# A top-8 mixture of experts: 48 of 64 experts scatter their results to rows of their own instead of adding them into tables

**Trace summary.** One profiled execution on the slowest core, in us unless ns is written; L12 is line 12 of the kernel. 1 busy time (PEld: TensorE's weight loads), 2 busy tenths in 40 slices (PEclk: granted clock), 3 DMA queues, 4 the chain that ended last, 5 costly groups with the idle time before them and its releaser, 6 DMA issues.

```text
span 421.7 us, 7917 instructions
## 1 busy us (share of the span) xinstructions
PE 299.7 (71%) x2088; PEld 199.0 (47%) x2110; DVE 231.3 (55%) x639; ACT 215.5 (51%) x485; POOL 234.7 (56%) x223
## 2 busy tenths in 40 slices
PE   4539598997899858889897400196979999998200
PEld 1325344654456535446544200195768677777100
DVE  4459956789786395886781230053444444444306
ACT  2457779897888828988883020033333333333100
POOL 6673611064237872277027757347778888888730
PEclk9999879999999968999998555599899999999755
DMA  7999999950035200033003287499999999996787
GB/s 210 357 352 332 210 196 207 383 205 2 0 98 207 99 0 0 0 112 125 18 2 123 92 272 265 131 333 245 232 245 183 151 160 155 164 154 75 152 191 244
DMA packets 58764, 70.47 MB, mean 167 GB/s; under 512 B 5598, under 2 KB 56556, under 8 KB 58736
## 3 DMA queue, kind: packets, MB, share of 16 engines
q1 hardware_dynamic: 46448, 52.64, 43.2%
q0 software_dynamic: 12288, 17.49, 22.8%
HBM read 36.25 MB, written 35.39 MB: 170 GB/s over the span
## 4 chain that ended last, share of the span: by engine, by line
PE 23%; DMA 22%; issue 19%; DVE 15%; POOL 10%; ACT 6%; another core or an unknown queue 1%; SPq 1%; POOLq 1%; DVEq 1%; ACTq 0%
DMA acc<-ye,xe 19%; POOL slots L1332 7%; DVE nmax L968 6%; PE psO L596 5%; PE psST L583 4%; PE psS L563 3%; PE psT L555 2%; PE psO L606 2%; POOL acc L1373 2%; ACT ye L884 2%; DMA fin<-acc 1%; PE psX L508 1%; ACT probs L771 1%; PE psST L692 1%
## 5 line engine op out<-in xcount | busy, mean ns | idle before, releaser
L1373 POOL DMA_INDIRECT acc<-ye,xe x64 | 101.6, 1587 | 35.4 <-ACT ye L884 21.5
L968 DVE TENSOR_REDUCE nmax<-psS 128x2 f32<-128x512 f32 x128 | 83.5, 683 | 20.3 <-PE psS L563 12.5
L771 ACT ACTIVATE probs<-psST 128x512 f32<-128x512 f32 x128 | 70.7, 600 | 10.8 <-PE psST L583 9.8
L884 ACT ACTIVATE ye<-psT,xe 128x256 f32<-128x256 f32 x64 | 30.3, 473 | 76.1 <-DMA acc<-ye,xe 56.5
L1332 POOL DMA_INDIRECT slots<-rows,idx x48 | 47.4, 987 | 20.4 <-issue 16.0
L692 PE MATMUL psST<-wgu,xeT 128*128 (+1 forms) x256 | 54.2, 335 | 0.1
L1190 DVE TENSOR_TENSOR hsb<-psST,sg 128x96 f32<-128x96 f32 x64 | 16.5, 257 | 64.7 <-ACT sg L875 64.5
L583 PE MATMUL psST<-qm,kT 128*128 128x256 bf16 x256 | 46.6, 283 | 7.4 <-DVE nmax L968 4.9
L685 PE MATMUL psS<-identf,xe 128*128 128x128 f32 x128 | 26.0, 287 | 27.2 <-DMA xe<-slots 27.2
L563 PE MATMUL psS<-kT,qT 128*128 128x512 bf16 x106 | 38.4, 396 | 8.6 <-DVE nmax L968 7.9
L704 PE MATMUL psT<-wd,hT 96*128 (+1 forms) x128 | 42.7, 415 | 0.7 <-ACT ye L884 0.7
(11 more groups left out here) (165 smaller groups left out, 485.3 us busy)
## 6 DMA issues: line engine op xcount, KB each, us to landing
slots<-zrow SPq DMA_DIRECT2D x1, 10368.0 KB, 36.3
xe<-slots SPq DMA_DIRECT2D x64, 162.0 KB, 3.8
wgu<-in_L_ffn_gate_up_proj SPq DMA_DIRECT2D x24, 384.0 KB, 5.5
wd<-in_L_ffn_down_proj SPq DMA_DIRECT2D x4, 1536.0 KB, 25.5
acc<-zrow SPq DMA_DIRECT2D x4, 1152.0 KB, 14.0
fin<-acc SPq DMA_DIRECT2D x16, 256.0 KB, 5.0
wgu<-in_L_ffn_gate_up_proj SPq DMA_DIRECT2D x2, 1536.0 KB, 10.1
acc<-ye,xe POOLq DMA_INDIRECT x64, 4.9
```

The lines of the kernel that those rows point to most:

```text
L771: act.activation(probs[:, g % 2, j * 2 * N:(j + 1) * 2 * N], psST[j % 2][:], ACT.Exp, scale=SCALE).then_inc(exp_done, 1)
L884: act.activation(ye[:, r % ACCS, :], bank_y[r % 2][:, 0:D], ACT.Copy, scale=xe[:, r, bass.ds(D + e, 1)]).then_inc(ye_ready, 1)
L968: dve.tensor_reduce(nmax[:, g % 2, t, 2 * ct:2 * ct + 2], psS[t][:].rearrange("p (h k) -> p h k", h=2), AX.X, ALU.max, negate=True).then_i ...
L1373: pool.indirect_dma_start(out=acc[a], out_offset=bass.IndirectOffsetOnAxis(ap=xe[:, r, ID:ID + 1].bitcast(U32), axis=0), in_=ye[:, r % ACC ...
```

**Old kernel.**

| what | value |
|---|---|
| time, median of three | 422.0 us |
| span of the profiled execution | 421.7 us |
| PE / DVE / ACT / POOL busy | 71% / 55% / 51% / 56% |
| additions | about 279 us; the DMA of the last ones ends at 403.67 us in the chain |
| landing of an addition `acc<-ye,xe` (x64), median | 4.9 us |
| `nmax` on VectorE, 128x512 float32 (L968), mean | 683 ns |
| DMA `acc<-ye,xe`, share of the chain that ended last | 19% |
| fill of `slots` / of one `acc` | 10368 KB in 36.3 us / 1152 KB in 14.0 us |
| DMA queues: hardware / software | 52.64 MB, 43.2% / 17.49 MB, 22.8% of 16 engines' span |

**Computes.**

```python
x = x + tanh(g_xattn) * attention(layernorm(x), ctx, pos, Wq, Wkv, Wout, bout)
t = layernorm(x).reshape(-1, H)
probs = softmax(t @ router_weight.T)
topw, topi = top_k(probs, 8);  topw = topw / sum(topw)
flat_e = topi.reshape(-1)
pos = rank of the pair (token, expert) among the pairs of that expert
xe = zeros((E, C, H)).at[flat_e, pos].set(repeat(t, 8), mode='drop')
g, u = split(einsum('ech,ehf->ecf', xe, gate_up_proj))
ye = einsum('eci,eih->ech', silu(g) * u, down_proj)
y_flat = where(pos < C, ye[flat_e, pos], 0)
y = sum(y_flat.reshape(-1, 8, H) * topw[..., None], axis=1)
return x + tanh(g_ffn) * y
```

**Change tried.** Experts 0 to 47 scatter their weighted rows, without accumulation, to rows of their own in a new DRAM tensor `terms`: token times 8 plus the rank of the expert among the token's chosen ones; places that hold no token go to spare rows. `terms` is filled with zeros first. Only experts 48 to 63 accumulate, on four tables in turn. There are eight buffers `ye`. A row of `slots` grows from 324 to 384 words, since it holds a destination for every expert; VectorE works these out in `name_terms`. When the 48 scatters have landed, `terms` is read back in eight pieces of 1 MB, and VectorE sums eight terms a token in half tiles, ten of the sixteen between the steps of the last experts. The tables are read once their four additions are done, the last in four pieces. The fills of `terms` and `acc` are issued later than the fill of `acc` was.

```diff
-FINAL = 7
+SUMMED = 16
...
-    ROW = D + E + 4
+    ROW = D + 2 * E
     ID = D + E
+    SPARE = YES * P
...
+    terms = nc.dram_tensor("terms", [SPARE + T * TOPK, D], F32, kind="Internal").ap()
     acc = [nc.dram_tensor(f"acc{a}", [T + P, D], F32, kind="Internal").ap() for a in range(ACCS)]
+    PUT = E - SUMMED
+    termf = terms[SPARE:SPARE + T * TOPK, :].rearrange("(t p k) d -> p t (k d)", p=P, k=TOPK)
...
-        ye = sb("ye", [P, ACCS, D], F32)
+        ye = sb("ye", [P, YES, D], F32)
...
-        fin = [at(f"fin{a}", [P, NT, D], F32, arena + a * NT * D * 4) for a in range(ACCS)]
+        fin = at("fin", [P, NT, TOPK * D], F32, gu_base)
+        facc = [at(f"facc{a}", [P, NT, D], F32, arena + a * NT * D * 4) for a in range(ACCS)]
+        total = at("total", [P, NT, D], F32, arena + ACCS * NT * D * 4)
...
-        def acc_of(e):
-
-            return e % ACCS if e < E - FINAL else 1 + (e - E + FINAL) % (ACCS - 1)
-
-        def additions(a, e):
-
-            return sum(acc_of(x) == a for x in range(e))
-
-
-        by_end = sorted(range(ACCS), key=lambda a: max(e for e in range(E) if acc_of(e) == a))
...
             sp.wait_ge(slots_filled, 16)
+            for t in range(NT):
+                sp.dma_start(termf[:, t, :].rearrange("p (k d) -> p k d", d=D),
+                             zrow[:, 0:D].unsqueeze(1).to_broadcast([P, TOPK, D])).then_inc(terms_filled, 16)
+            for a in range(ACCS):
+                sp.dma_start(acc[a].rearrange("(t p) d -> p t d", p=P),
+                             zrow[:, 0:D].unsqueeze(1).to_broadcast([P, NT + 1, D])).then_inc(acc_filled, 16)
+            sp.wait_ge(terms_filled, 16 * NT)
...
-                sp.wait_ge(acc_done[r % ACCS], 16 * ((RING // ACCS) * (it - 1) + r // ACCS + 1))
+                sp.wait_ge(term_out[r % YES], 16 * ((RING // YES) * (it - 1) + r // YES + 1))
...
-            for n, a in enumerate(by_end):
-                sp.wait_ge(acc_done[a], 16 * additions(a, E))
-                for b in range(B):
-                    sp.dma_start(fin[a][:, b * TB:(b + 1) * TB, :],
-                                 acc[a].rearrange("(t p) d -> p t d", p=P)[:, b * TB:(b + 1) * TB, :]
-                                 ).then_inc(fin_in[n] if n < ACCS - 1 else fin_last_in[b], 16)
-            for b in range(B):
-                sp.wait_ge(out_ready, b + 1)
-                sp.dma_start(of[:, b * TB:(b + 1) * TB, :], xall[:, b * TB:(b + 1) * TB, :]).then_inc(out_done, 16)
-            sp.wait_ge(out_done, 16 * B)
+            for i in range(YES):
+                sp.wait_ge(term_out[i], 16 * (PUT // YES))
+            for t in range(NT):
+                sp.dma_start(fin[:, t, :], termf[:, t, :]).then_inc(fin_in[t], 16)
+            for a in range(ACCS):
+                sp.wait_ge(acc_done[a], 16 * (SUMMED // ACCS))
+                there = acc[a].rearrange("(t p) d -> p t d", p=P)
+                if a < ACCS - 1:
+                    sp.dma_start(facc[a][:], there[:, 0:NT, :]).then_inc(facc_in[a], 16)
+                else:
+                    for i in range(NT // 2):
+                        sp.dma_start(facc[a][:, 2 * i:2 * i + 2, :], there[:, 2 * i:2 * i + 2, :]).then_inc(facc_last_in[i], 16)
+            for i in range(NT // 2):
+                sp.wait_ge(out_ready, i + 1)
+                sp.dma_start(of[:, 2 * i:2 * i + 2, :], xall[:, 2 * i:2 * i + 2, :]).then_inc(out_done, 16)
+            sp.wait_ge(out_done, 16 * (NT // 2))
...
-                if isinstance(e, int) and e >= ACCS:
-                    act.wait_ge(acc_done[acc_of(e - ACCS)], 16 * additions(acc_of(e - ACCS), e - ACCS + 1))
+                if isinstance(e, int) and e >= PUT + YES:
+                    act.wait_ge(acc_done[(e - YES) % ACCS], 16 * ((e - YES - PUT) // ACCS + 1))
                 else:
-                    need(act, acc_done[r % ACCS], 16 * ((RING // ACCS) * rounds + r // ACCS))
-                act.activation(ye[:, r % ACCS, :], bank_y[r % 2][:, 0:D], ACT.Copy,
+                    need(act, term_out[r % YES], 16 * ((RING // YES) * rounds + r // YES))
+                act.activation(ye[:, r % YES, :], bank_y[r % 2][:, 0:D], ACT.Copy,
                                scale=xe[:, r, bass.ds(D + e, 1)]).then_inc(ye_ready, 1)
...
+            def name_terms(region, b, part):
+
+                if part == 0:
+                    hold(dve, chosen_ready, b)
+                    for t in range(TB):
+                        last = dve.tensor_tensor_scan(cut[:, t, :], chosen[:, t, :], chosen[:, t, :], 0.0,
+                                                      ALU.add, ALU.max)
+                    last.then_inc(nth_ready, 1)
+                else:
+                    dve.wait_ge(firsts, 1)
+                    hold(dve, nth_ready, b)
+                    for t in range(TB):
+                        dve.tensor_scalar(rows_of(region)[:, t, ID + PUT:ROW].bitcast(I32), chosen[:, t, PUT:E], 0.0,
+                                          token[:, bass.ds((b - 1) * TB + t, 1)], ALU.mult, ALU.add)
+                        last = dve.tensor_scalar(rows_of(region)[:, t, ID:ID + PUT].bitcast(I32), cut[:, t, 0:PUT],
+                                                 first_term[:, bass.ds((b - 1) * TB + t, 1)], None, ALU.add)
+                    last.then_inc(ids_ready, 1)
...
-                      7: ([], ["p0"], ["w0", "p1"], ["p2"], ["p3", "p4"])}
+                      7: (["i0"], ["p0"], ["w0", "p1"], ["p2", "i1"], ["p3", "p4"])}
...
+            for part in range(2):
+                name_terms("tail", B, part)
...
+            def add_terms(t, half):
+
+                part = slice(half * (D // 2), (half + 1) * (D // 2))
+                if half == 0:
+                    dve.wait_ge(fin_in[t], 16)
+                    need(dve, fin_links, 2 * t - 1)
+                    if t > 0:
+                        dve.scalar_tensor_tensor(xall[:, t - 1, :], total[:, t - 1, :], gates[:, 3:4], xall[:, t - 1, :],
+                                                 ALU.mult, ALU.add).then_inc(fin_links, 1)
+                last = dve.tensor_reduce(total[:, t, part], fin[:, t, :].rearrange("p (k d) -> p d k", d=D)[:, part, :],
+                                         AX.X, ALU.add)
+                if half:
+                    last.then_inc(fin_links, 1)
+
+            halves = [(t, h) for t in range(NT) for h in range(2)]
             for s in range(LOOPS * RING + 3, E + 1):
                 estep(s, s)
-
-
-            for n, a in enumerate(by_end[:-1]):
-                dve.wait_ge(fin_in[n], 16 * B)
-                need(dve, fin_links, n)
-                dve.scalar_tensor_tensor(xall[:], fin[a][:], gates[:, 3:4], xall[:], ALU.mult,
-                                         ALU.add).then_inc(fin_links, 1)
-
-            for b in range(B):
-                mine = xall[:, b * TB:(b + 1) * TB, :]
-                dve.wait_ge(fin_last_in[b], 16)
-                dve.wait_ge(fin_links, ACCS - 1)
-                dve.scalar_tensor_tensor(mine, fin[by_end[-1]][:, b * TB:(b + 1) * TB, :], gates[:, 3:4], mine,
+                if s > E - 10:
+                    add_terms(*halves.pop(0))
+            for t, h in halves:
+                add_terms(t, h)
+            dve.wait_ge(fin_links, 2 * NT - 1)
+            dve.scalar_tensor_tensor(xall[:, NT - 1, :], total[:, NT - 1, :], gates[:, 3:4], xall[:, NT - 1, :],
+                                     ALU.mult, ALU.add).then_inc(fin_links, 1)
+            for a in range(ACCS - 1):
+                dve.wait_ge(facc_in[a], 16)
+                dve.wait_ge(fin_links, 2 * NT + a)
+                dve.scalar_tensor_tensor(xall[:], facc[a][:], gates[:, 3:4], xall[:], ALU.mult, ALU.add).then_inc(fin_links, 1)
+            for i in range(NT // 2):
+                two = slice(2 * i, 2 * i + 2)
+                dve.wait_ge(facc_last_in[i], 16)
+                dve.wait_ge(fin_links, 2 * NT + ACCS - 1)
+                dve.scalar_tensor_tensor(xall[:, two, :], facc[ACCS - 1][:, two, :], gates[:, 3:4], xall[:, two, :],
                                          ALU.mult, ALU.add).then_inc(out_ready, 1)
...
-            pool.iota(zrow[:, ID:ID + 1].bitcast(I32), [[0, 1]], base=T, channel_multiplier=1).then_inc(zrow_ready, 1)
+            pool.iota(zrow[:, ID:ID + PUT].bitcast(I32), [[0, PUT // YES], [P, YES]], base=0, channel_multiplier=1)
+            pool.iota(zrow[:, ID + PUT:ROW].bitcast(I32), [[0, SUMMED]], base=T, channel_multiplier=1).then_inc(zrow_ready, 1)
...
-            def add_rows(e, r, rounds):
-                a = acc_of(e) if isinstance(e, int) else r % ACCS
-                pool.wait_ge(ye_ready, e + 1)
-
-                hold(pool, acc_done[a], 16 * (additions(a, e) if isinstance(e, int) else
-                                              (RING // ACCS) * rounds + r // ACCS))
-                pool.indirect_dma_start(out=acc[a],
-                                        out_offset=bass.IndirectOffsetOnAxis(ap=xe[:, r, ID:ID + 1].bitcast(U32), axis=0),
```

(82 more changed lines are left out.)

**Estimate beforehand.** Result buffers and GpSimd set the old pace; with plain scatters TensorE, at 1.65 us an expert, would pace the first 48. Sum: 422 - 13 + 2 + 5 - 4 = 412 us, range 403 to 423.

**Outcome.** New time over old: 0.984, so faster.

The changed kernel took 415.5 us (median; 415.15 to 416.25) against 422.5 us for the kernel before, measured again beside it (four executions of each): ratio 0.984, 95% interval 0.980 to 0.988. It is faster by 1.6%. The profiled execution took 414.0 us against 421.7 us.

The account below looks back on a forecast made before the run.

Parts of the forecast that it names:

- first 48 experts: Stretch of the first 48 additions, from 279 to about 372 us: 93 us become 79 us at TensorE's 1.65 us each; 13 us less.
- routing: Larger records and the term names cost VectorE a little, some of it in the routing tail: 2 us more.
- last 16 additions: Last 16 experts, adding on four tables beside 8.4 MB of term reads: about 2.3 us an addition, 37 against 32 us; 5 us more.
- end after the last addition: Kernel's end, 18 us before: table reads spread out and four smaller last pieces; 4 us less.
- the half sums fit beside the additions: In the last 16 experts, VectorE's 16 half sums, about 1.2 us each, fit beside additions taking 37 us.
- The rival: Transfers bound the end: 14.7 MB from about 362 us at 230 GB/s, 64 us, ending at 430 us; slower by over 1%: 0.14.

**Why the prediction was right in its sum, with its terms mis-sized.**

The forecast was 412 us, faster; the kernel took 415.5 us (422.5 us before, ratio 0.984, interval 0.980 to 0.988). Three of the four terms had the right sign, but all four sizes were off, and the errors nearly cancel. That the sum came out so close is luck:

| term | forecast, us | measured, us |
|---|---|---|
| first 48 experts | -13 | -23.4 |
| routing | +2 | +3.6 |
| last 16 additions | +5 | +10.8 |
| end after the last addition | -4 | +1.2 |
| in all | -10 | -7.7 |

**The main cause of the gain: plain scatters on GpSimd.** The forecast said that GpSimd's instruction would fall from 1587 to about 987 ns and that TensorE would then set the pace. It fell to 972 ns, and TensorE was busy without a break from 310 to 340 us. With the 48 scatters made to accumulate again, and their rows and eight buffers kept, GpSimd's instruction was 1.55 us, the pace 1.86 us an expert instead of 1.42, and the kernel took 436.6 us instead of 415.5 us. So the plain scatter is worth 21 us; rows of their own and eight buffers alone gave 2.5 us of the 23.4 us. That run changes two things at once, GpSimd's time and the accumulation in the transfers, and the transfer engines were full in it (a share of 1.06 from 310 to 340 us, against 0.83 with the plain scatters). That GpSimd was the limit is read from its trace, where it issued with a gap of 0.30 us only, and from the last additions of the kernel with little read back and small half sums: there too GpSimd took 1.55 us and 0.30 us, 1.86 us an addition, with the transfer engines at a share of 0.64 from 370 to 380 us.

**Mis-sized: the gain of the first 48 experts, forecast 13 us, measured 23.4 us.** The pace of TensorE was taken as 1.65 us an expert, with 0.66 us for the two down multiplications. That was no steady value: undisturbed they take 0.43 us, and the pace is 1.42 us, which is 48 x 0.23 = 11 us. The step chosen began at 332.05 us, right behind a wait of TensorE for VectorE; what lengthens the two multiplications there was not isolated. The kernel before has the steady pace too, for three steps without a wait:

```profile
316.01 0.60 PE L704 MATMUL psT<-wd,hT 96*128 x2
...
317.44 0.60 PE L704 MATMUL psT<-wd,hT 96*128 x2
...
318.86 0.60 PE L704 MATMUL psT<-wd,hT 96*128 x2
```

They are 1.43 and 1.42 us apart.

**Mis-sized: the loss of the last 16, forecast 5 us, measured 10.8 us.** That they would get worse, since 8.4 MB of terms are read beside the additions, was right. The forecast had 2.3 us an addition, from six additions in the 15 us from 275 to 290 us in the kernel before. But the first of the six was issued at 279.28 us and the last at 289.77 us:

```profile
279.28 1.60 POOL L1373 DMA_INDIRECT acc<-ye,xe  x1 [11.17 <-ACT ye L884]
...
289.77 1.56 POOL L1373 DMA_INDIRECT acc<-ye,xe  x1 [0.30 <-issue]
```

That is 2.1 us a step, so this stretch did not show what the reads would cost. From the fifth issue to the thirteenth, 359.85 to 387.84 us, a step took 3.5 us, since additions landed after 9.5 us in the median and up to 12.6 us, with four tables to take turns.

**Wrong: that the half sums fit beside the additions.** VectorE's sums of the terms were put at 1.2 us each by the 683 ns of a reduction of 512 elements, though twice 683 ns is already 1.37 us; they took 1.87 us, 1.83 ns an element against 1.33. Sixteen of them, with the experts' own copies between, kept VectorE busy from 363 to 400 us. Runs show that this is a second bound, as late as the first: with 2.0 instead of 8.4 MB of terms read, the landings came back to 4.5 us and the kernel took 413.4 us (0.981 of before); with half sums of 0.28 us and all terms read it took 414.9 us (0.984); with both 404.3 us (0.961). Reads and sums together cost 11 us; neither alone can be taken away with profit.

**Wrong: an end 4 us shorter.** The forecast counted the end from 403.67 us and called that the end of the last addition, 18 us before the end of the kernel. It is the landing of the third last; the last landed at 409.9 us, 11.8 us before the end. In the changed kernel the last landed at 401.0 us, and 13.0 us followed. From the start of VectorE's addition of the third table on, both kernels take 8.1 us (413.62 to 421.7 us before, 405.93 to 414.0 us after), and both add the last table in four pieces of 128x512, so the pieces did not become smaller and saved nothing.

**The routing, forecast +2 us, was 3.6 us.** The experts start that much later. The indices of the last batch are ready at 250.4 us instead of 246.9 us. 1.2 us of it arose in the last batch's routing, where two scans (0.75 us) and four operations (some 0.7 us) stand ahead of the placing, and partly beside waits. The other 2.3 us were there before that; no run isolated them.

**The rival.** That the transfers would bound the end and bring 430 us did not come: they moved 355 to 365 GB/s from 360 to 380 us, while the terms were read, where 230 had been assumed. The same reads did stretch the additions' landings, so the rival had the right place and the wrong rate.

**Four buffers would have lost it.** With four result buffers instead of eight the changed kernel took 426.6 us, slower than before (1.013). In the steady part four are enough for 1.42 us; 5.5 us were lost in the first 48. The rest was lost in the last 16, where landings take up to 14.6 us: the experts stopped for a buffer, and VectorE's last half sum began at 409.6 instead of 398.1 us.

The Trainium skill, "DMA: Bandwidth & Descriptors", Queues, rings and completion order, says that every DMA engine takes turns, packet by packet, between the queues that have work for it. The traces agree with that: an addition of 128 KB issued beside a queue of 8.4 MB landed after 12.5 us and did not wait for the whole queue, whose slowest piece took 27.6 us.

**What to carry to other kernels.**

When work is moved off the accumulating path, price the engine step (here 1.55 against 0.97 us) and the next bound (TensorE at 1.42 us) from a stretch where that engine does not wait. Work that is put beside the last stretch, here a read of 8.4 MB and a reduction by VectorE, can lengthen a serial chain through its latency, although all fits by bandwidth. Before a stage is measured by the chain of waits, look up which transfer its mark is: here the landing taken for the last one was the third last. When two chains end together, an experiment that shortens one shows nothing: cut both before calling either harmless, and look for an engine without idle time next to the chain.

**What the runs showed of the hardware.**

- An indirect DMA of 128 rows costs GpSimd 0.97 us plain and 1.55 us accumulating, with 0.3 us between two; the same instruction into the same rows, with and without accumulation, showed both.
- A reduction whose input steps 1 KB from element to element took 1.87 us for 1024 elements (1.83 ns each), while one over 512 elements of PSUM took 683 ns (1.33 ns each). The Trainium skill, "Vector Engine (DVE) Microarchitecture Reference", 5.2 Measured stream behaviour on trn2, gives, measured with an operation of two sources, 1.73 ns a column when one source hops 4 KB at every element and about 75 ns an instruction, an estimate of 1.85 us for 1024 from that page. The trace agrees with 1.87 us for steps of 1 KB, though no run here varied the order of reading.
- Beside reads at 355 to 365 GB/s a landing of 4.9 us became 9.5 us in the median and up to 12.6 us; with 2.0 MB of terms read instead of 8.4 MB the median was 4.5 us.
